# Convolution taps on VectorE, heads normalised in two halves, the stabiliser broadcast in two transfers

## The diff under test

The taps: ScalarE evicts the transposed rows scaled by the last tap into an accumulator, and VectorE adds the three other taps shifted by one, two and three columns straight from PSUM; the columns past the end are the carry to the next chunk. The silu reads the accumulator. On TensorE the key projection moves up behind the query projection, and the value projection of the next step is cut in two pairs of sequences, one before the down projection and one after the scores; ScalarE's and VectorE's lists follow this. ScalarE's cuts in the row of exponentiated heads move from 2, 3, 5 to 1, 2, 4. The normalisation runs on sequences 0 and 1 before the last head sum and on 2 and 3 behind it. The broadcast is issued as two transfers of 1 MB with a semaphore each, and each half of the mask waits for its own.

```diff
-            xup = [mix(f"xup{g}", [P, KT, G, TAPS - 1 + L]) for g in range(2)]
+            conv = [mix(f"conv{g}", [P, KT, G, L + TAPS - 1]) for g in range(2)]
-        EARLY = 2
-        MID = 3
-        LATE = 5
+        EARLY = 1
+        MID = 2
+        LATE = 4
 # SyncE
-                sp.dma_start(decay[st.g][:, :, :].rearrange("p r w -> p (r w)"), stab_dram[st.g].partition_broadcast(P)).then_inc(decay_in[st.g], 16)
+                half = GH // 2 * RW
+                sp.dma_start(decay[st.g][:, 0:GH // 2, :].rearrange("p r w -> p (r w)"), stab_dram[st.g][0:half].partition_broadcast(P)).then_inc(decay_low_in[st.g], 16)
+                sp.dma_start(decay[st.g][:, GH // 2:, :].rearrange("p r w -> p (r w)"), stab_dram[st.g][half:].partition_broadcast(P)).then_inc(decay_high_in[st.g], 16)
 # TensorE
-            def convolve(st):
-                for k in range(KT):
-                    wait(pe_, xup_kept, KT, st, k + 1)
-                    wait(pe_, carry_saved, 1, st.before, 1)
-                    for tap in range(TAPS):
-                        last = T.matmul(PJ[k][:, :], tap_diag[:, k, tap, :], xup[st.g][:, k, :, tap:tap + L], start=tap == 0, stop=tap == TAPS - 1)
-                    last.then_inc(conv_out, 1)
             def turn_k(st):
-                        wait(pe_, xm_ready, KT, st.next, j + 1)
+                        wait(pe_, conv_out, KT, st.next, j + 1)
             def slot(st):
                 project_qk(st, wq, 0)
-                if not is_last(st):
-                    convolve(nx)
+                project_qk(st, wk, 2)
                 if pv.exists:
                     turn_h(pv)
-                project_qk(st, wk, 2)
-                if pv.exists:
                     turn_og(pv, False)
                 turn_k(st)
+                if not is_last(st):
+                    project_vg(nx, (0, 1))
                 if pv.exists:
                     project_down(pv, False)
                 score(st, 0)
                 if ppp.exists:
                     rank(ppp)
                 if not is_last(st):
-                    project_vg(nx)
+                    project_vg(nx, (2, 3))
                 score(st, 1)
 # VectorE
-            def carry_taps(st):
-                wait(dve, conv_out, KT, st, KT)
-                V.tensor_copy(xup[st.g][:, :, :, 0:TAPS - 1].rearrange("p k b t -> p (k b) t"),
-                              xup[st.g][:, :, :, L:L + TAPS - 1].rearrange("p k b t -> p (k b) t")).then_inc(carry_saved, 1)
+            def convolve(st):
+                acc = conv[st.g]
+                wait(dve, conv_begun, KT, st, KT)
+                head = acc[:, :, :, 0:TAPS - 1].rearrange("p k b t -> p (k b) t")
+                tail = acc[:, :, :, L:L + TAPS - 1].rearrange("p k b t -> p (k b) t")
+                V.tensor_tensor(head, head, tail, ALU.add).then_inc(conv_steps, 1)
+                wait(dve, conv_steps, 6, st, 1)
+                V.memset(tail, 0.0).then_inc(conv_steps, 1)
+                for by in range(1, TAPS):
+                    for k in range(KT):
+                        wait(dve, conv_steps, 6, st, 2 if by == 1 else 2 * by - 1 + k)
+                        at = acc[:, k, :, by:by + L]
+                        V.scalar_tensor_tensor(at, PJ[k][:, :].rearrange("p (b t) -> p b t", b=G), taps[:, k, TAPS - 1 - by:TAPS - by], at,
+                                               ALU.mult, ALU.add).then_inc(conv_out if by == TAPS - 1 else conv_steps, 1)
             def slot(st):
+                if not is_last(st):
+                    convolve(nx)
                 if pv.exists:
                     gate_output(pv)
-                if not is_last(st):
-                    carry_taps(nx)
                 if ppp.exists:
                     choose(ppp)
+                if not is_last(st):
+                    bias_gates(nx, (0, 1))
                 if pv.exists:
                     add_residual(pv)
                 weigh_scores(st, range(0, 4))
                 if ppp.exists:
                     place_rows(ppp)
                 if not is_last(st):
-                    bias_gates(nx, range(G))
+                    bias_gates(nx, (2, 3))
                     sigmoid_gates(nx)
...
                 sum_heads(st, 2)
+                normalise(st, 0)
                 if pp.exists:
                     find_top(pp)
                 if not is_last(st):
                     keep_factors(nx)
                 sum_heads(st, 3)
-                normalise(st)
+                normalise(st, 1)
 # ScalarE
-            def keep_x(st):
+            def begin_conv(st):
                 for k in range(KT):
                     src = PJ[k][:, :].rearrange("p (b t) -> p b t", b=G)
                     wait(act, xup_T, KT, st, k + 1)
-                    wait(act, carry_saved, 1, st.before, 1)
-                    A.activation(xup[st.g][:, k, :, TAPS - 1:], src, ACT.Copy).then_inc(xup_kept, 1)
+                    wait(act, xm_ready, KT, st.before, k + 1)
+                    A.activation(conv[st.g][:, k, :, 0:L], src, ACT.Copy, scale=taps[:, k, TAPS - 1:TAPS]).then_inc(conv_begun, 1)
             def slot(st):
                 keep_q(st)
+                keep_k(st)
                 started = st.n if isinstance(st.n, int) else 1
                 if started:
                     exp_weights(st, range(0, EARLY))
...
                     silu_x(nx)
                     A.preload_act_table_set("natural_log_exp_and_others")
-                keep_k(st)
+                keep_k_tm(st)
                 exp_weights(st, range(EARLY if started else 0, MID))
-                keep_k_tm(st)
+                if not is_last(st):
+                    keep_v(nx, (0, 1))
                 exp_weights(st, range(MID, LATE))
                 if not is_last(st):
-                    keep_v(nx)
+                    keep_v(nx, (2, 3))
                     exp_gates(nx)
 # GpSimd
             def mask(st):
-                wait_apart(pool, (ident_ready, 1), (decay_in[st.g], 16 * (st.c + 1)))
-                for j in range(2):
+                for j, landed in enumerate((decay_low_in, decay_high_in)):
+                    wait_apart(pool, (ident_ready, 1), (landed[st.g], 16 * (st.c + 1)))
```

More of the change, by code:

```diff
@@ L197, in build @@
             ones_row = mix("ones_row", [GH, L])
-            tap_diag = mix("tap_diag", [P, KT, TAPS, P])
             ids_T = mix("ids_T", [P, NC + 1, B], I32)
@@ L322, in build @@
         xup_T = sem("xup_T")
-        xup_kept = sem("xup_kept")
-        diag_ready = sem("diag_ready")
+        conv_begun = sem("conv_begun")
+        conv_steps = sem("conv_steps")
         conv_out = sem("conv_out")
-        carry_saved = sem("carry_saved")
         xm_ready = sem("xm_ready")
@@ L343, in build @@
         stab_out = sem2("stab_out")
-        decay_in = sem2("decay_in")
+        decay_low_in = sem2("decay_low_in")
+        decay_high_in = sem2("decay_high_in")
         cols_T = sem("cols_T")
@@ L493, in stabilisers @@
                 wait_apart(sp, (pe_in, 16), (row_factors, 4 * st.n + 4))
-                wait_dma(sp, decay_in, st.before)
+                wait_dma(sp, decay_high_in, st.before)
                 sp.dma_start(stab_dram[st.g].rearrange("(r w) -> r w", w=RW), row_stab[:, :]).then_inc(stab_out[st.g], 16)
@@ L645, in turn_h @@
             def turn_h(st):
-                wait(pe_, h_normed, 1, st, 1)
+                wait(pe_, h_normed, 2, st, 2)
                 for k in range(KT):
@@ L670, in turn_k, with project_vg @@
                     last.then_inc(k_T, 1)
-            def project_vg(st):
+            def project_vg(st, batches):
                 wait(pe_, xm_ready, KT, st, KT)
-                for b in range(G):
+                for b in batches:
                     if b < 2:
@@ L835, in _ @@
             first = Step(0, 0)
-            pe_.wait_ge(diag_ready, 1)
             turn_x(first)
-            convolve(first)
-            project_vg(first)
+            project_vg(first, range(G))
             turn_gates(first)
@@ L1013, in sum_heads @@
                 else:
-                    wait(dve, h_normed, 1, st.prev, 1)
+                    wait(dve, h_normed, 2, st.prev, 2)
                 V.tensor_tensor(inter[:, :, :], i[:, 0:NH * E1].rearrange("p (h e) -> p h e", h=NH),
@@ L1029, in sum_heads, with normalise @@
                 last.then_inc(state_kept, 1)
[L1031 to L1041, removed]
+            def normalise(st, half):
+                first, rows = 4 * half, slice(half * GH // 2, (half + 1) * GH // 2)
+                two = slice(2 * half, 2 * half + 2)
+                wait(dve, out_summed, G, st, 2 * half + 2)
+                dot = osum[:, two, :, DH].rearrange("p b h -> p (b h)")
+                V.scalar_tensor_tensor(den[:, 0, rows], dot, -1.0, dot, ALU.mult, ALU.max).then_inc(den_steps, 1)
+                wait(dve, den_steps, 8, st, first + 1)
+                V.tensor_tensor(den[:, 1, rows], den[:, 0, rows], cols[st.g][:, 2, rows], ALU.max).then_inc(den_steps, 1)
```

(26 more changed lines are left out.)

## The program it belongs to

```
h = pe[x]                                            # embedding rows
x_mlstm, x_og = split(layernorm(h) @ W_up.T)
y = causal depthwise convolution of x_mlstm, 4 taps  # per channel
x_mlstm = silu(y + conv_b)
q, k, v = x_mlstm @ Wq.T, @ Wk.T, @ Wv.T ; input and forget gates from x_mlstm too
h = chunkwise mLSTM(q, k, v, gates)                  # num / (max(|den|, exp(-m)) + eps)
h = (h + skip * x_mlstm) * silu(x_og)
h = h @ W_down.T                                     # added to the embedding
```

## Where the time went without the edit

| | before |
|---|---|
| median of 3 runs | 2057.27 us (2056.43 to 2057.82) |
| the profiled execution, its time and its span | 2059.12 us, 2057.3 us |
| busy in 200 to 1400 us: TensorE, VectorE, ScalarE, GpSimd | 1122.21, 765.21, 585.81, 696.68 us |
| granted TensorE clock in 200 to 1400 us, 1400 to 1500 us, 1500 to 2057 us | 1.00, 0.82, 0.80 |
| diagonal matmuls of the convolution, whole kernel | 227.0 us, x512 |
| landing of the 2 MB broadcast after its issue, median | 8.4 us, x32 |
| GpSimd's masking, mean of one half | 2.396 us |

### Profiler output for the unedited kernel

How to read it: one execution, slowest core, us unless ns; L and a number is a source line. 1 busy time by engine, 2 the same in 40 slices (tenths; PEclk the granted TensorE clock), 3 DMA queues, 4 the chain that set the end, 5 groups by cost and what they waited for, 6 DMA issues and landing times. The chain is left out here.

```text
span 2057.3 us, 37261 instructions
## 1 busy us (share of the span) xinstructions
PE 1680.7 (82%) x10851; PEld 1247.4 (61%) x10851; DVE 1121.6 (55%) x3764; ACT 862.1 (42%) x2126; POOL 1077.1 (52%) x1009
## 2 busy tenths in 40 slices
PE   2799999999999999999999999999639998886000
PEld 1477677776677776677776677776527776664000
DVE  4156566676566666566666566766553333444222
ACT  1444454544454444554444555444215554443000
POOL 1333466555666556666556666556450004777776
PEclk8899999999999999999999999999759999999555
DMA  3423232233232233222232232233133445665343
GB/s 92 145 81 114 73 101 96 94 101 106 84 101 94 91 104 105 87 97 94 93 111 96 90 100 89 92 117 90 47 95 132 134 133 170 210 202 173 99 106 87
DMA packets 128042, 222.49 MB, mean 108 GB/s; under 512 B 20895, under 2 KB 84677, under 8 KB 123845
## 3 DMA queue, kind: packets, MB, share of 16 engines
q1 hardware_dynamic: 85509, 124.45, 18.1%
q0 software_dynamic: 30912, 76.07, 13.4%
q10 hardware_dynamic: 11520, 20.98, 2.6%
HBM read 160.82 MB, written 60.61 MB: 108 GB/s over the span
## 5 line engine op out<-in xcount | busy, mean ns | idle before, releaser
L1657 POOL DMA_INDIRECT expert_rows<-slot_out,slot_idx x256 | 246.9, 965 | 277.4 <-issue 276.8
L1426 ACT ACTIVATE decay<-decay,cols 128x128 f32<-128x128 f32 x1024 | 312.3, 393 | 94.8 <-POOL decay L1586 94.8
L738 PE MATMUL bank<-v,decay 128*128 128x132 f32 x2048 | 285.3, 283 | 52.9 <-DVE decay L982 52.9
L1598 POOL DMA_INDIRECT slot_in<-xn,slot_i x256 | 252.3, 986 | 98.1 <-issue 77.0
L738 PEld LDWEIGHTS bank<-v,decay 128*128 128x128 f32 x2048 | 250.8, 191 | 64.1 <-DVE decay L982 59.0
L1605 POOL TENSOR_TENSOR v_w<-v,cols 128x1056 f32<-128x1056 f32 x32 | 63.5, 1984 | 395.8 <-DVE cols L1005 382.5
L628 PE MATMUL bank<-xup,tap_diag 128*128 128x512 f32 x512 | 227.0, 595 | 0.0
L982 DVE TENSOR_TENSOR decay<-bank,decay 128x512 f32<-128x512 f32 x256 | 165.0, 687 | 41.0 <-ACT decay L1426 32.4
L879 PE MATMUL bank<-tile_xT,w_now 128*128 128x512 f32 x320 | 163.4, 636 | 25.7 <-DVE tile_xT L1271 25.2
L1586 POOL TENSOR_SCALAR_AFFINE_SELECT decay<-decay 128x2048 f32<-128x2048 f32 x64 | 152.2, 2396 | 47.5 <-DMA decay<-stab_dram 47.5
L628 PEld LDWEIGHTS bank<-xup,tap_diag 128*128 128x128 f32 x512 | 97.1, 190 | 124.3 <-issue 124.0
(11 more groups left out here) (188 smaller groups left out, 2932.1 us busy)
## 6 DMA issues: line engine op xcount, KB each, us to landing
decay<-stab_dram SPq DMA_DIRECT2D x32, 2064.0 KB, 8.4
tile_rows<-slot_in SPq DMA_DIRECT2D x80, 256.0 KB
slot_out<-tile_out ACTq DMA_DIRECT2D x80, 256.0 KB
h<-h_sb SPq DMA_DIRECT2D x32, 256.0 KB, 2.3
h_again<-h SPq DMA_DIRECT2D x32, 256.0 KB, 3.3
out<-out_rows SPq DMA_DIRECT2D x32, 256.0 KB, 2.9
slot_in<-xn,slot_i POOLq DMA_INDIRECT x256, 2.2
expert_rows<-slot_out,slot_idx POOLq DMA_INDIRECT x256
```

The costliest lines, as they stand in the source:

```text
L738: last = T.matmul(o[:, k * HPK * E1:(k + 1) * HPK * E1], decay[st.g][:, b * NH + k * HPK + r, 0:L], v1[st.g][:, b, k, r, :, :].rearrange(" ...
L1426: last = A.activation(e, e, ACT.Exp, bias=cols[st.g][:, 0, b * NH + h:b * NH + h + 1])
L1598: Q.indirect_dma_start(out=slot_in[:, :], out_offset=bass.IndirectOffsetOnAxis(ap=slot_i[st.g][:, j:j + 1], axis=0), in_=xn[st.g][:, j % G ...
L1657: Q.indirect_dma_start(out=expert_rows[st.g][:, j, :], out_offset=None, in_=slot_out[0:rows, :], in_offset=bass.IndirectOffsetOnAxis(ap=sl ...
```

## Measured

The kernel now needs 4.1% more time.

The changed kernel takes 2140.72 us (median of 4 runs, 2138.69 to 2145.90) against 2057.39 us before (median of 4): 1.0406 times the time before, 95% interval 1.0392 to 1.0420, so 83 us slower. The profiled execution has a span of 2140.0 us.

The account below looks back on a forecast made before the run. TensorE was taken to set the pace in the mixing stage. Per step -7.0 + 2.0 + 1.5 + 1.2 + 0.6 = -1.7 us, times some 31 steps -53 us, gave 2005 us, range 1975 to 2048.

Parts of the forecast that it names:

- TensorE sets the pace, and the convolution lies in its line with 7.03 us a step: Mixing stage: TensorE waits only about 3 us of a 44.0 us step; removing 16 diagonal matmuls saves 7.03 us.
- Six taps cost VectorE 0.70 us each: VectorE, mixing stage: six tap instructions take 4.2 us a step, about 4.7 us with two small ones.
- The first half of the normalisation puts about 2.0 us ahead of the last head sum: VectorE: splitting the normalisation delays the last head sum, so the next query projection starts some 2 us later.
- The second half, and all else on VectorE, keeps its length: VectorE, mixing stage: no lengthening of instructions was counted; the whole normalisation had taken 2.7 us, its large product 1.23 us.
- The two transfers of 1 MB bring nothing: Mask's broadcast: its first half may start earlier, but GpSimd's weighing of values holds it and its end has slack; gain nothing.
- The waits grow by 5.3 us a step (2.0 + 1.5 + 1.2 + 0.6): TensorE, per step: 2.0 us for head sums, 1.5 for the silu, 1.2 for masked scores, 0.6 for taps meeting the output gate.
- a collision with the output gate: VectorE, mixing stage: the taps collide with the output gate, adding 0.6 us a step.
- TensorE keeps its full clock through these waits: TensorE, mixing stage: the 2005 us sum includes no clock loss from its waits; such loss was only the slower case.
- the way to the other side: TensorE loses full clock in part of the steps: +3 us a step, 2100 us; chance of a slower kernel 0.15.
- The sum, 2005 us: Whole kernel: -1.7 us a step over some 31 mixing steps, -53 us, the rest untouched.

Follow-up runs that it names:

- the taps alone: Changed kernel with the normalisation in one piece again and the broadcast as one 2 MB transfer, keeping the taps and their TensorE and ScalarE moves: 2047.06 us, ratio 0.9952.

## Looking back

### Why the prediction was wrong

The measured outcome first: the kernel became 83 us slower, where 52 us faster was forecast, because two things that the forecast had at nothing ate more than the 7.03 us a step that the diagonal matmuls gave back. Three instructions of the second half of the normalisation on VectorE were each held for the length of a GpSimd instruction (the two small ones 1.9 us instead of 0.17 us, the product 2.15 instead of 0.69). And TensorE, waiting in four to five places a step, ran part of its matmuls at 1.2 instead of 2.4 GHz (granted clock 0.90 instead of 1.00, 4.35 us more work a step). Holding the mask back until the normalisation is done took 64 us off the changed kernel, filling TensorE's waits with useless matmuls that fit took 66 us off, and both together 132 us, to 2008.7 us.

- **TensorE sets the pace, and the convolution lies in its line with 7.03 us a step.** Right. With the two costs away the step is 42.22 us against 43.67, filler included. (The 16 matmuls are 16 instructions of eight matmuls; a float32 matmul shows as two.)
- **Six taps cost VectorE 0.70 us each.** Right: 129.4 us for 192, 0.67 us each, and as long beside a running mask (4.04 us for six).
- **The first half of the normalisation puts about 2.0 us ahead of the last head sum.** Nearly right: it took 1.6 us. Against the kernel before, the wait of the query projection grew only from 30.1 / 27 = 1.1 to 50.8 / 26 = 2.0 us. But with the taps alone that wait had all but gone (2.6 us in all), and the halves put it back.
- **The second half, and all else on VectorE, keeps its length.** This step failed first. Its five instructions took 7.1 us in the changed kernel and 2.05 us with the mask held back behind them. The trace of the kernel before held a warning that went unread: its product of 1024 columns took 1.23 us where it started ahead of the mask and 2.9 to 3.1 us where it started behind, in 12 of 28 steps between 200 and 1400 us. The two engines were in each other's way, and only the order in which they came kept the small steps out of it.
- **The two transfers of 1 MB bring nothing.** Failed, and to the bad side. The 0.8 us that the mask waited for the 2 MB were the gap in which the small steps passed. With taps and two transfers, but the normalisation whole, the kernel took 2126.8 us against 2047.1 us with the taps alone.
- **The waits grow by 5.3 us a step (2.0 + 1.5 + 1.2 + 0.6).** They grew by 5.58 us, but the agreement is partly luck. The wait for the taps, 47.0 / 26 = 1.8 us, stood in the place of a collision with the output gate that was put at 0.6, and was there because VectorE was held; that for the head sums grew by 0.9 and not 2.0. Those for the masked scores grew by 1.2 us and for the silu by 1.4 us, as forecast.
- **TensorE keeps its full clock through these waits.** This failed too. The loss was named as the way to the other side, with 3 us a step, 2100 us and a chance of 0.15 for a slower kernel; it came, with 4.35 us a step. Rows of the kernel before could have raised its chance: its granted clock was 0.94 in 50 to 200 us, where TensorE was busy for 129.6 us of 150, and 0.82 in 1400 to 1500 us, where it was busy for 74.4 us of 100. The waits in the changed kernel were 0.8 to 2.9 us long, three of them within 7 us. The Trainium skill, page "TensorE: Matmul & The Clock Gate", section "HAM oscillation — how this bites in real kernels", tells of a kernel whose matmuls start slow again behind each wait for data, about 3 to 5 us long. The trace here shows the same behind shorter waits for VectorE and ScalarE, at most 2.9 us.
- **The sum, 2005 us.** With the mask held back and the waits filled it is 2008.7 us, so the arithmetic of what was counted held to a few us; what was not in it, the held instructions and the clock, made the 132 us. That kernel has two edits that the forecast did not have, and its mask still holds the addition at the head of the taps (24 carried columns, the first thing VectorE does for them) in about every second step, so the closeness is in part luck.

Holding the mask back further, until the addition at the head of the taps is done, gained nothing over holding it behind the normalisation (2071.9 and 2076.5 us). The waits show why: TensorE's for the taps fell from 17.9 to 0.5 us and that for the silu rose from 46.8 to 60.3 us, since ScalarE has a head of the mask to exponentiate before the silu. What the taps' own place ahead of the output gate costs was not measured by itself. The taps alone, with the moves that belong to them, took 2047.1 us, 10 to 12 us less than before. Nor were those moves (the key projection, the split value projection, ScalarE's cuts) measured one by one.

### What to carry to other kernels

An engine's gap can be what another engine's small instructions live on. Before a transfer is made to land earlier, or an instruction list is shifted by a microsecond, look at which VectorE instructions without a PSUM operand then run beside a GpSimd instruction. Here three in a chain, two of them of 16 columns, cost three GpSimd instructions of 2 us; a reciprocal between them cost nothing. And when work is taken off a TensorE that hardly waits, price what is left at the clock it will get with the waits that the new order makes. Five waits of 0.8 to 2.9 us in a step cost a tenth of the clock here, and useless matmuls that fit into them gave 66 us back, while twice as many gave nothing.

### What the runs showed of the hardware

- A VectorE addition of 16 columns took 1.91 us beside GpSimd's masking of 2048 columns, and the mean of all 51 such additions in 200 to 1400 us was 1.06 us; with the mask behind them it was 0.175 us. The one that started first went first in the steps read here. With two transfers and the normalisation whole, the mask started 0.16 us ahead of the addition and held it. In the kernel before, the product that started 0.18 us ahead of the mask took 1.23 us, and the one that started 0.15 us behind it 2.92 us.
- A reciprocal of 16 columns took 0.25 us, and six taps that read PSUM and one SBUF tensor 4.04 us, beside a running GpSimd instruction as without one.
- Two transfers of 1 MB issued one behind the other landed a median 7.3 us after their issue (both taken together), one of 2 MB 8.4 us. So halving took 1.1 us off, not half of the time.
- Between the normalisation and the head of the taps VectorE stood still for 2.3 to 2.6 us with nothing to wait for that the profile shows, in every second step, 12 times (29.0 us in all) in the kernel with the mask held back until that head is done. The loop over chunks holds two steps and turns back 12 times, so the turn of the loop is the likely cause. Before the change VectorE waited 5.7 to 7.7 us for TensorE at that place, which would have hidden it. This was not tried by itself.
